# A scan mixer, two expert mixtures and an attention on one core: another order of the mixer's loop, and other ends and fronts of the stages

**Trace summary.** How to read it: one execution, slowest core, us unless ns; L and a number is a source line. 1 busy time by engine, 2 the same in 40 slices (tenths; PEclk the granted TensorE clock), 3 DMA queues, 4 the chain that set the end, 5 groups by cost and what they waited for, 6 DMA issues and landing times. The chain is left out here.

```text
span 914.0 us, 11670 instructions
## 1 busy us (share of the span) xinstructions
PE 660.9 (72%) x3803; PEld 495.0 (54%) x3803; DVE 602.2 (66%) x1101; ACT 487.0 (53%) x941; POOL 574.0 (63%) x443
## 2 busy tenths in 40 slices
PE   3898987899878998789886564799422952289941
PEld 1366666676567765667675343566312841266631
DVE  6587778887798876979995888532104498843210
ACT  1588796787867878787980464123103247013310
POOL 6059768697596976879985420788750051078874
PEclk9979997899988999879978775599775876569976
DMA  5135445444433544543651633133323005123332
GB/s 140 69 106 174 136 134 174 139 158 143 141 139 139 161 140 139 163 161 118 204 188 47 209 92 98 45 45 41 39 23 99 1 1 161 30 53 41 43 33 22
DMA packets 68698, 95.60 MB, mean 105 GB/s; under 512 B 15289, under 2 KB 48866, under 8 KB 68642
## 3 DMA queue, kind: packets, MB, share of 16 engines
q1 hardware_dynamic: 56818, 85.19, 28.9%
q0 software_dynamic: 11264, 8.66, 7.2%
q10 hardware_dynamic: 560, 1.05, 0.4%
HBM read 81.73 MB, written 13.11 MB: 104 GB/s over the span
## 5 line engine op out<-in xcount | busy, mean ns | idle before, releaser
L356 POOL TENSOR_TENSOR product<-state,c_all 128x1024 f32<-128x1024 f32 x128 | 301.4, 2375 | 115.1 <-DVE state L594 98.4
L594 DVE TENSOR_TENSOR_SCAN state<-decay,m_psum 128x1024 f32<-128x1024 f32 x64 | 145.1, 2281 | 33.7 <-PE m_psum L768 20.9
L594 DVE TENSOR_TENSOR_SCAN state<-decay,carry,m_psum 128x1024 f32<-128x1024 f32 x64 | 147.8, 2337 | 21.5 <-issue 9.9
L435 ACT ACTIVATE drive_T<-dtu_T,b_T 128x128 f32<-128x128 f32 x448 | 142.1, 390 | 37.2 <-PE m_psum L768 36.8
L742 PE MATMUL m_psum<-ident,product 128*128 128x128 f32 x1024 | 146.4, 290 | 5.8 <-POOL product L356 5.7
L477 ACT ACTIVATE decay<-dt,decay_rate 128x1024 f32<-128x1024 f32 x128 | 144.6, 1138 | 2.9 <-DVE state L594 2.8
L1098 ACT ACTIVATE f_f_T<-f_psum,shared_b_T 128x512 f32<-128x512 f32 x64 | 44.0, 687 | 175.3 <-PE f_psum L1408 175.1
L742 PEld LDWEIGHTS m_psum<-ident,product 128*128 128x128 f32 x1024 | 123.4, 150 | 24.9 <-issue 14.9
L840 POOL DMA_INDIRECT f_got<-f_table,f_tokens x64 | 66.0, 1032 | 100.0 <-DVE f_tokens L1249 41.9
L768 PE MATMUL m_psum<-ident,drive_T 128*128 128x128 f32 x640 | 93.3, 294 | 23.4 <-DVE state L594 15.0
L768 PEld LDWEIGHTS m_psum<-ident,drive_T 128*128 128x128 f32 x640 | 80.1, 152 | 45.7 <-DVE state L594 23.9
(11 more groups left out here) (198 smaller groups left out, 993.3 us busy)
## 6 DMA issues: line engine op xcount, KB each, us to landing
c_all<-c_dram SPq DMA_DIRECT2D x128, 512.0 KB, 3.9
f_table<-f_rows SPq DMA_DIRECT2D x2, 2176.0 KB, 9.6
X<-in_L_attn_a_x SPq DMA_DIRECT2D x4, 512.0 KB, 7.4
f_w_raw<-in_L_ffn_fc2s SPq DMA_DIRECT2D x1, 2048.0 KB, 16.7
between<-f_f SPq DMA_DIRECT2D x1, 2048.0 KB, 8.7
X<-between SPq DMA_DIRECT2D x4, 512.0 KB, 7.5
out<-f_f SPq DMA_DIRECT2D x1, 2048.0 KB, 8.7
carry<-state SPq DMA_DIRECT2D x64, 0.5 KB, 1.7
```

The lines of the kernel that those rows point to most:

```text
L356: pool.tensor_tensor(product[:, n % RING, :], state[:, n % RING, :], c_all[:, n % RING, :], ALU.mult).then_inc(product_ready, 1)
L435: act.activation(drive_T[:, turn % TURNS, i], dtu_T[:, k, i], ACT.Copy, scale=b_T[:, g % 2, i, s:s + 1]).then_inc(act_drive, 1)
L594: dve.tensor_tensor_scan(state[:, n % RING, :], decay[:, n % RING, :], pair(n).rearrange("p a t -> p (a t)"), 0.0 if starts_batch(g) else ...
```

**Timings so far.**

| | us |
|---|---|
| median of 3 runs (915.99 to 918.4) | 916.13 |
| the profiled execution | 916.01 |
| its span, first to last instruction | 914.0 |
| busy in the span: TensorE | 660.9 |
| VectorE | 602.2 |
| GpSimd | 574.0 |
| ScalarE | 487.0 |

**Computes.**

```
x = x + mixer(norm(x))        # below
x = x + experts(norm(x))      # 8 experts choose 512 tokens each; norm, 128->512, gelu, 512->128, weighted, scattered
x = x + attention(norm(x))    # linear attention: Q K^T V without softmax, 64 wide
x = x + experts(norm(x))      # the same weights again
```

```
xz = x @ W_in;  x_m, z = split(xz)                     # 256 channels each
u = silu(conv4(x_m) + conv_b)                          # along the tokens, per channel
dt_low, B, C = split(u @ W_x, [64, 80])                # 64, 16, 16
dt = softplus(dt_low @ W_dt + b_dt)
state[s] = exp(-dt * exp(A_log[s])) * state[s] + dt * u * B[s]     # 16 states per channel, along the tokens
y = sum over s of state[s] * C[s] + u * D
out = (y * silu(z)) @ W_out
```

**Change tried.** In the loop: other makers, other steps for the pieces, kinds with lags of their own, banks handed to whichever piece was free first, the skip split over states 2 and 14 of a half, and the first sum of a half issued together with the second. In the front: ScalarE normalises the first eight tiles, VectorE copies their transposes, 20 matmuls on the identity run at the beginning, and the decays and broadcasts of steps 0 and 1 (`EAGER`) are issued before `bT`. In the mixtures: ScalarE makes the base X + f as one scaled copy after its rows; the table is stored first and the gathers wait for it alone; two copies of weights per six rows; SP waits for the scatters and fetches X again at the end of the first mixture's block; the block is opened with `no_gpsimd_drain=True`. In attention the fetch is gone and the statistics of a quarter start with it.

```diff
         LAG = 3
-        ACT_LATER, DVE_LATER = 2, 1
-        TAKE_Y = LAG + 1
-        MAKERS = ("dddapadapadapada", "adapadadpdadapda")
+        TAKE_Y = 4
+        ACT_LATER = {"u": 2, "z": 2, "mixed": 2, "v": 3, "bT": 4, "turn": 2}
+        DVE_LATER = {"mixed": 1, "v": 3, "back": 1, "out": 1}
+        MAKERS = ('dddpapadaapadaad', 'pdddpdapdpdpadaa')
         EARLY = 3
+        EAGER = 2
+        SKIPS = (2, 14)
...
+        V_AT, BACK_AT, OUT_AT, TURN_AT = ((26, 0), (21, 4), (5, 5), (31, 6))
+        U_AT = ((8, 8, 9, 10), (11, 11, 11, 12), (15, 15, 16, 17), (17, 19, 19, 20))
+        Z_AT, MIXED_AT, BT_AT = ((8, 12, 18, 19), (23, 24), 29)
         def beside(g):
-            out = [("v", g, 1, t, (1,)) for t in range(TB)]
-                out += [("back", g - 1, 1, t, (4,)) for t in range(TB)]
-                out += [("out", g - 1, 0, t, (5 + t,)) for t in range(TB)]
-            out += [("turn", g, 1, t, (9,)) for t in range(TB)]
-            u_at = ((10, 10, 11, 11), (12, 12, 13, 13), (14, 14, 15, 15), (16, 17, 17, 18))
-            z_at = (11, 13, 16, 18)
-            out += [("back", g, 0, t, (21,)) for t in range(TB)]
-                out += [("mixed", g + 1, 0, t, (22 + t,) * KB) for t in range(TB)]
-                out += [("v", g + 1, 0, t, (25,)) for t in range(TB)]
-                out += [("bT", g + 1, 0, 0, (29,))]
-                out += [("turn", g + 1, 0, t, (30,)) for t in range(TB)]
+            out = [("v", g, 1, t, (V_AT[1],)) for t in range(TB)]
...
-        SOFTEN_0, SOFTEN_1 = 25 + ACT_LATER, 1 + ACT_LATER
-        SILU = 18 + ACT_LATER
-        DTU_0, DTU_1 = 25 + 4, 1 + 4
+        SOFTEN_0, SOFTEN_1 = (at + ACT_LATER["v"] for at in V_AT)
+        SILU = max(U_AT[-1][-1] + ACT_LATER["u"], Z_AT[-1] + ACT_LATER["z"])
+        DTU_0, DTU_1 = (at + 3 for at in V_AT)
...
             std(0, 1)
-            take_turned(0)
-            take_turned(1)
+            act.wait_ge(ln_ready, 1)
+            for i in range(CT):
+                act.activation(xn[:, i, :], X[:, i, :], ACT.Identity, bias=shift[:, i:i + 1],
+                               scale=rstd[:, i:i + 1]).then_inc(normed, 1)
...
+                if piece[0] == "bT":
...
+                    for n in range(EAGER):
+                        fade(n)
...
+            at = scale_and_shift(0, 1, token_stats(0, at))
+            at = token_stats(1, at)
+            for g in range(TB):
+                take_turned(g)
...
+            WARM = 20
+            for i in range(WARM):
+                pe.matmul(psum[:, PIECE, 0:P], ident[:], ident[:], start=True, stop=True)
...
                 if kind == "bT":
...
+                    for n in range(EAGER):
+                        broadcast(n)
...
+                if s in SKIPS:
...
-                    for i in range(CT):
+                    for i in range(BT * SKIPS.index(s), BT * (SKIPS.index(s) + 1)):
...
                 if n >= LAG:
-                    sum_state(n - LAG)
+                    late = (n - LAG) % NS
+                    if late == 1:
+                        sum_state(n - LAG - 1)
+                    if late:
+                        sum_state(n - LAG)
...
-            block = ctx.enter_context(nc.Block())
+            block = ctx.enter_context(nc.Block(no_gpsimd_drain=True))
...
-                sp.wait_ge(base_ready, 4)
-                sp.dma_start(dst.rearrange("(i p) d -> p i d", p=P), f[:]).then_inc(stored, 16)
                 sp.wait_ge(rows_ready, TILES)
                 sp.wait_ge(weights_ready, HALVES)
-                sp.dma_start(table.rearrange("(i p) d -> p i d", p=P), rows[:]).then_inc(stored, 16)
-                sp.wait_ge(stored, 32)
+                sp.dma_start(table.rearrange("(i p) d -> p i d", p=P), rows[:]).then_inc(table_stored, 16)
+                sp.wait_ge(base_ready, TILES)
+                sp.dma_start(dst.rearrange("(i p) d -> p i d", p=P), f[:]).then_inc(base_stored, 16)
...
+                for r in range(2):
+                    sp.wait_ge(scattered[r], 16 * KT * TWO)
+                quarter = TILES // 4
+                for n, landed in enumerate(reloaded):
+                    sp.dma_start(X[:, n * quarter:(n + 1) * quarter, :],
+                                 dst[n * quarter * P:(n + 1) * quarter * P, :].rearrange("(i p) d -> p i d", p=P)
+                                 ).then_inc(landed, 16)
...
-                for n in range(4):
-                    part = slice(n * quarter, (n + 1) * quarter)
-                    pool.wait_ge(f_turned, (n + 1) * quarter // 4)
-                    pool.tensor_tensor(f[:, part, :], X[:, part, :], f[:, part, :],
-                                       ALU.add).then_inc(base_ready, 1)
-                pool.wait_ge(stored, 32)
+                pool.wait_ge(table_stored, 16)
...
-                pool.wait_ge(scattered[(E - 1) % 2], 16 * KT * TWO)
-                pool.wait_ge(scattered[(E - 2) % 2], 16 * KT * TWO)
...
-                    if first_use and i % 2:
+                    if first_use and i % ROWS == ROWS - 1:
+                        take_w(i // ROWS)
+                if first_use:
+                    for n in range(TILES // ROWS, 2 * E):
+                        take_w(n)
+                act.wait_ge(f_turned, NB)
+                act.wait_ge(scale1_ready, 1)
+                for i in range(TILES):
+                    act.activation(f[:, i, :], X[:, i, :], ACT.Identity, bias=shift[:, i:i + 1],
+                                   scale=scale_1[:, i:i + 1]).then_inc(base_ready, 1)
...
-                    dve.wait_ge(o_free, e + 1)
+                    if e < AHEAD:
+                        dve.wait_ge(base_stored, 16)
+                    else:
+                        dve.wait_ge(o_free, e + 1 - AHEAD)
```

More of the change, by code:

```diff
@@ L216, in mamba @@
         PIECES += FINISH
-        SOFTEN_0, SOFTEN_1 = 25 + ACT_LATER, 1 + ACT_LATER
-        SILU = 18 + ACT_LATER
-        DTU_0, DTU_1 = 25 + 4, 1 + 4
+        SOFTEN_0, SOFTEN_1 = (at + ACT_LATER["v"] for at in V_AT)
+        SILU = max(U_AT[-1][-1] + ACT_LATER["u"], Z_AT[-1] + ACT_LATER["z"])
+        DTU_0, DTU_1 = (at + 3 for at in V_AT)
         PAIRED = ("v", "turn", "back", "out")
-        BANK_OF = []
-        for piece in PIECES:
-            before = BANK_OF[-1] if BANK_OF else 1
-            BANK_OF.append(0 if piece[0] in PAIRED and piece[3] == 0 else 1 - before)
+        BANK_OF, busy = [], [(-1, 0), (-1, 1)]
+        for kind, _, _, t, when in PIECES:
+            bank = t if kind in PAIRED else min(busy)[1]
+            busy[bank] = (when[-1] if when else -1, bank)
+            BANK_OF.append(bank)
         FORMER = [max((m for m in range(n) if BANK_OF[m] == BANK_OF[n]), default=None)
@@ L708, in unit, with broadcast @@
                     last.then_inc(projected, 1)
+            WARM = 20
+            for i in range(WARM):
+                pe.matmul(psum[:, PIECE, 0:P], ident[:], ident[:], start=True, stop=True)
+            def broadcast(n):
+                g, k, s = place(n)
+                for t in range(TB):
+                    last = pe.matmul(pair(n)[:, t, :], pick_r[SPLIT:P, s, :],
+                                     b_split[SPLIT:P, g % 2, t * BANK:(t + 1) * BANK],
+                                     start=True, stop=True)
+                last.then_inc(b_bcast, 1)
+            assert all(maker(n) == "dve" for n in range(EAGER))
             for g in range(TB):
@@ L755, in _ @@
                         pe.wait_ge(b_ready, TB * (g + 1))
-                    if maker(n) == "dve":
-                        for t in range(TB):
-                            last = pe.matmul(pair(n)[:, t, :], pick_r[SPLIT:P, s, :],
-                                             b_split[SPLIT:P, g % 2, t * BANK:(t + 1) * BANK],
-                                             start=True, stop=True)
-                        last.then_inc(b_bcast, 1)
+                    if n < EAGER:
+                        pass
+                    elif maker(n) == "dve":
+                        broadcast(n)
                     else:
@@ L1417, in _, with attention @@
                         turn_rows(1)
[L1420 removed]
+def attention(nc, X, ident, x_loaded, wq, wk, wv, wo):
     HD, DM = wq.shape
@@ L1456, in attention @@
         mix = sb("mix", [P, BATCH, DM])
-        x_loaded = [sem(f"x_loaded{n}") for n in range(4)]
         loaded = sem("loaded")
```

123 lines of the change are left out of this document (74 added, 49 removed).

**Effect.** The edit saved 5.1% of the run time.

The changed kernel takes **869.23 us** (median of 4 executions, 867.32 to 875.14) against 916.06 for the one before: ratio 0.949, 95% interval 0.945 to 0.954, or 47 us gained. The profiled execution took 868.72 us, span 866.4.

| stage | before | after | difference | forecast |
|---|---|---|---|---|
| start to the first scan | 51.0 | 55.9 | +5.0 | -4.2 |
| first to last scan's start | 437.2 | 404.9 | -32.3 | -32 |
| last scan to the first mixture | 18.0 | 15.7 | -2.3 | 0 |
| its front, to the first search | 26.3 | 24.7 | -1.6 | -1.6 |
| search, to the first gather | 41.1 | 39.9 | -1.2 | -1.9 |

The account below looks back on a forecast made before the run. The loop was taken to be bound by waits between four engines, not one engine's work. Gains of 32 (loop), 4.2, 3.2, 1.9, 7.4 and 5.3 sum to 54: 916 - 54 = 862 us, range 850 to 882.

Parts of the forecast that it names:

- The loop, -32: Mixer's scan loop: new makers and places cut waits, full period to 106 us from 116.3; 32 us less, bounds -18 and -42.
- the 5 us that I had added for queues: Full loop period: 5 us added to 5 of named waits, for queues three deep on ScalarE and GpSimd.
- The slow rival: Loop: TensorE loses its full clock because u's matmuls are spread thinner; about 990 us in all, chance 0.02.
- the row that I set against the rule: Profile stretch 425 to 450 us: nearly all 151 matmul records called transposes, granted clock 1.00, so transposes keep the clock.
- The mixer's front, -4.2: Before the first scan: ScalarE normalises, u starts about 1.5 us earlier, broadcasts wait less; -4.2 us, bounds -1.5 and -6.
- The mixtures' fronts, 2 x -1.6: Before each mixture's search: GpSimd no longer adds X to f, one delay less; -3.2 us together, bounds 0 and -5.
- The first gather, -1.9: First mixture: the gather goes when its tokens are ready instead of waiting for the table; -1.9 us.
- Its price, counted as 0: First mixture: the base's 2 MB move during the first gathers; 0 to +3 us, taken as 0.
- the rival of the base's store: The base's store collides with the first gathers and following scatters; +3 to +5 us, 866 us in all, chance 0.06.
- The joint, -7.4: First mixture's exit to attention: GpSimd's drain dropped and SP fetches X at 682.1, so attention starts sooner; -7.4 us.
- The end, -5.3: Second mixture's exit at the kernel's end: GpSimd's drain dropped; -5.3 us, bounds 0 and -5.6.
- 852: Rival of more gain than forecast: only the 5 us of waits stay in each loop period; 852 us, chance 0.08.

Follow-up runs that it names:

- old_places: The changed kernel with the pieces of u, z, mixed, v, turn and out and ScalarE's takes back in their former states; 887.22 us.
- out_later: The changed kernel with the pieces ahead of the loop alternating banks, plus both out pieces a state later and ScalarE's copies a state sooner; 861.89 us.
- old_makers: The changed kernel with the former split of drives, 12 VectorE, 14 ScalarE, 6 GpSimd a period; 879.94 us.
- both: Alternating-banks kernel with the first mixture's base made earlier and ScalarE copying turned dtu one state, B three states after the turn; 862.47 us.
- banks: The changed kernel, but the eleven pieces ahead of the loop get their two banks in turn; 861.36 us.

**Why the prediction came out as it did.**

The forecast was 862 (850 to 882), the result 869.2: 7 us of the 54 forecast are missing. The front alone missed its forecast by 9 us and the first mixture's experts theirs by 3; gains that weren't forecast make up for 5.

- **The loop, -32: right** in size (-32.3) and nearly in its waits. By period it gave 8.0, 10.8, 12.2 and 1.3 us for a forecast of 10, 10.3, 11.3 and 0.2. Out 2.57 for a forecast of 1.6, state 12 1.70 for 1.9, three of 0.3 as said, 0.8 for ScalarE's z; decay was never late at 23. But the decay of state 30 and the last drive, for which I had 0.5 together with the rest of the half's end, cost 2.6. The period came out at 105.4 for 106 because of the 5 us that I had added for queues that "My account leaves out": the waits it does name were to make 5 us and all that are listed make 8.5. What the 5 us would be was not in the account, so this closeness is partly luck. Undone one by one, the places are worth 18, the sums and D u 11, the makers 6.
- **The slow rival** is refuted. With u's matmuls spread thinner the granted clock of a full period rose from 0.91 to 0.95 and 0.97; old_places, with u as dense as before, has 0.95 and 0.98, so it wasn't the spreading that raised it. The Trainium skill, "TensorE: Matmul & The Clock Gate", Part 4, says that transposes don't count for the clock as matmuls do; this loop, in which most of TensorE's records are transposes (440 of some 600 in a full period of before), didn't lose its clock by it. But the row that I set against the rule, 425 to 450 us, isn't the proof I took it for: besides 137 transposes it holds eight of z's matmuls of 128x512 and six broadcasts, which take 6.3 us of it. In after, the four longest stretches of the loop with transposes alone (10.8, 10.8, 10.2 and 9.4 us) show 0.84, 0.84, 0.52 and 1.00: one of them ran at the higher level throughout, the others didn't, and what decided it stays open.
- **The mixer's front, -4.2: wrong**, it was +5.0. The step that failed is the one that let u start 1.5 us earlier and all behind it follow. u did start 2.1 us earlier (15.18 for 17.29), what is behind it didn't follow: I priced what ScalarE and VectorE do there and took the pieces' banks as before, though the new choice of banks stood in the diff and applies ahead of the loop too. With alternating banks the front gives 3.4 of the 4.2. That error is worth 8.35 us in the profile and 7.9 in the medians.
- **The warming products, counted as nothing: right**, within the spread.
- **The mixtures' fronts, 2 x -1.6: right in the first** (-1.6); in the second the front and the search together gave 1.0.
- **The first gather, -1.9:** -1.2. Its tokens are there 39.0 us after the search begins, as in before; but the gather goes 0.9 us behind them, not 0.3. **Its price, counted as 0, was 2.9**: the rival of the base's store, to which I gave 0.06 and 3 to 5 us (and the sum's own bounds 0 to 3), is what happened in the first mixture. I took 0 because no row showed the pair, though the sum had the base start after the last weights there; from the first gather's issue and the store's 10 us one could have seen that they meet.
- **The joint, -7.4:** -8.5, and not by the drain, as I had it. X is fetched sooner because SP no longer waits for GpSimd, and with the drain put back the joint is as short.
- **The end, -5.3:** -5.1, of which the drain is 3.2. The size was right, but that it was all the drain was not.
- **Not forecast:** -3.1 in attention and -2.3 at the mixer's end. The busy time and the count of TensorE's records say what they are: in attention 179 records took 28.19 us at a granted 0.76 in before and 24.54 at 0.86 now. Attention's part is 33.3 us in all thirteen changed kernels, so this gain belongs to the change, though nothing shows by which edit. The mixer's end ran at a granted 0.78 in before and 1.00 now; with the same code it took 15.6 to 18.0 us in the changed kernels (before: 18.0), so its 2.3 us may be this execution's luck. No run here sets the clock by itself, so what chose these levels stays open.
- **Two sums of the rivals don't come out.** Slower by 44 us in each of four periods is 862+176 = 1038, not "about 990"; and 852 takes the 5 us off two periods, not off each. Neither touches the forecast.

So an error of 9 us in the front and a rival that came true (+2.9) stand against 5 us that weren't forecast and came with a higher granted clock: the range held, but the forecast's closeness is partly the sum of opposite misses.

**What to carry to other kernels.**

When a change replaces a rule that assigns buffers, run the new rule by hand over the pieces that have no time of their own (start and end), not only over the loop it was written for: a tie in a key put all of u and mixed on one bank here and cost 8 us. In a loop whose engines are all near 90% busy, an account of each engine's load between two hand-over points predicted the waits within 1 us, but for those of the half's end (2.6 for 0.5); moving one wait alone moved it elsewhere (out_later), moving load out of the dense states took it from 7.4 to 2.5 us (old_places against after). Ask of every large transfer that a change lets go later what small, latency-bound transfer now starts beside it.

**What was not expected of the hardware.**

- A 2 MB store beside indirect gathers lengthened the first one from 7.3 us to 10.8 us between issue and use; 9.5 where the store was issued 2.2 us ahead of the gather instead of 2.8 behind it.
- The same code of the front took 55.9, 58.9 and 62.0 us to the first scan in three kernels whose pieces wait for each other (after, old_makers, old_places), and 47.2 to 49.0 in the nine with the banks in turn and the drives ahead. u's first eight records took 5.35, 5.06 and 6.64 us in the three, where the granted clock from 19 to 21 us was 1.00, 0.93 and 0.50. Without the waits it varies too: u's first 16 records took 8.50 us in out_later (0.95 from 19 to 21 us) and 10.12 in the kernel called both (0.50 there, 0.63 in the next 2 us).
- The end of the mixer varies with the granted clock from execution to execution: from the last scan to the first gather 80.2 us in banks (granted 1.00 over the mixer's last products) and 82.6 in old_makers (0.81), with the same instructions there. With the front's 1.8 us and the loop's 3 us, single profiles of this kernel can't settle 3 us in the whole; the first mixture's experts (107.2 to 108.5 us with the store beside them, 105.1 without) can be told apart.
- The granted clock reads 1.00 until its first fall, while matmuls run at the rate of the lower level (three records in 2 us instead of six).
